# Attention and FFN block on 8 cores: every pair's shift rows transposed in place and copied by ScalarE, exponents three ticks closer to the maxima

### Which function is being tuned?

```python
def attn(x, wq, bq, wk, bk, wv, bv, wo, bo, rel_bias):      # called on layernorm(x)
    q, k, v = proj(wq, bq), proj(wk, bk), proj(wv, bv)       # heads x 512 x 8
    scores = einsum('bhqd,bhkd->bhqk', q, k) / sqrt(8)
    bias = rel_bias[bucket(key - query)]                     # constant but for a band
    p = softmax(scores + bias)
    return einsum('bhqk,bhkd->bhqd', p, v).merge_heads() @ wo.T + bo
def ffn(x, W_r, W_k, W_v, mu_r, mu_k):                       # called on layernorm(x)
    x_prev = x shifted by one position
    r = sigmoid(mix(x, x_prev, mu_r) @ W_r.T)
    k = relu(mix(x, x_prev, mu_k) @ W_k.T) ** 2
    return r * (k @ W_v.T)
x = x + attn(layernorm(x)); x = x + ffn(layernorm(x))
```

### What does the change do?

All pairs are transposed straight to their partitions, in eight small matmuls. ScalarE copies the two sides (one instruction for each) of pairs 0 to 6, and of pair 7 side 0, with VectorE taking the other. `shift_rows` and its DMAs are gone. Exponent unit e starts at tick 14 + 2e, where it was at 15, 17, 19 and 21 for the first four and at 17 + 2e from then on. The fillers of ticks 12 and 14 go; the projection of the bias moves from tick 14 to 12. The loads of stacks 5 to 7 wait for 4, 8 and 12 exponent units, the loads of the output and FFN weights for 16; GpSimd prepares the FFN weights after pair 5's split, not pair 3's.

```diff
-SHIFT_LAG, LOADED_LAG, EXP_LAG = 4, 4, 9
-DIRECT_PAIRS = (0, 1, PAIRS - 1)
-FIRST_LOADED = 2
-FIRST_EXPS = (15, 17, 19, 21)
+SHIFT_LAG, EXP_LAG = 4, 6
...
-SELECT_TICK, V_TICK, PROJ_BIAS_TICK = 2, 6, 14
+SELECT_TICK, V_TICK, PROJ_BIAS_TICK = 2, 6, 12
...
-            sp.dma_start(wo_packed[:, :, :], wo_rows).then_inc(wo_loaded, 16)
-            sp.dma_start(w_sb[:, FR:FV + 1, :], weights[:, FR:FV + 1, :]).then_inc(ffn_loaded, 16)
             for t in range(2):
                 sp.wait_ge(image_written[t], 16 * PARTS)
 
-            for p in range(FIRST_LOADED, PAIRS - 1):
-                if p + FIRST_PAIRS < PAIRS:
-                    load_stacks(p + FIRST_PAIRS)
-                load_shift(p)
-                if p == 5:
-                    sp.wait_ge(o_packed_zeroed, 1)
-                    pack_output(0)
-            pack_output(1)
+            for p in range(2 * FIRST_PAIRS, PAIRS):
+                if p > 2 * FIRST_PAIRS:
+                    sp.wait_ge(exped, NB * (p - 2 * FIRST_PAIRS))
+                load_stacks(p)
+            sp.wait_ge(exped, NB * FIRST_HEADS)
+            sp.dma_start(w_sb[:, FR:FV + 1, :], weights[:, FR:FV + 1, :]).then_inc(ffn_loaded, 16)
+            sp.dma_start(wo_packed[:, :, :], wo_rows).then_inc(wo_loaded, 16)
+            sp.wait_ge(o_packed_zeroed, 1)
+            for g in range(PACKED_GROUPS):
+                pack_output(g)
...
             def exp_scores(e, a):
                 p, kb = e // NB, e % NB
-                if kb == 0 and p in DIRECT_PAIRS:
-
-                    pe.wait_ge(shift_placed, 2 * DIRECT_PAIRS.index(p) + a + 1)
-                elif kb == 0 and a == 0:
-
-                    pe.wait_ge(shift_loaded[p % 2], 32 * ((p - FIRST_LOADED) // 2 + 1))
+                if kb == 0:
+                    pe.wait_ge(shift_placed[a], p + 1)
...
-                if 1 <= t < FIRST_EXPS[0] and t not in SELECT_TICKS and t not in V_TICKS:
+                if 1 <= t < TILES + EXP_LAG and t not in SELECT_TICKS and t not in V_TICKS and t != PROJ_BIAS_TICK:
                     keep_warm_chunks(spare_bank)
...
-                if p in DIRECT_PAIRS:
+                if p is not None:
                     transpose_shift_rows(p)
-                elif p is not None:
-                    transpose_shift(p)
...
+            def place_shift(p, a):
+                rows = slice(SIDE * a, SIDE * a + SHIFTS)
+                act.wait_ge(rows_transposed, 2 * p + a + 1)
+                nc.scalar.activation(q_stack[rows, p, :], turn_bank("shift", p)[rows, :], ACT.Copy
+                                     ).then_inc(shift_placed[a], 1)
...
                 e = exp_unit_at(t - 1)
-                if p in DIRECT_PAIRS[:-1]:
-                    place_shift(p)
+                if p is not None:
+                    for a in range(2 if p < PAIRS - 1 else 1):
+                        place_shift(p, a)
                 if e is not None:
                     exponentials(e)
...
-                if p == 3:
+                if p == 5:
                     prepare_ffn_weights()
```

More of the change, by code:

```diff
@@ L260, in attention_ffn_program @@
         shift_parts = [sb(f"shift_parts{n}", [P, 2, 2, NB], BF16) for n in range(2)]
-        shift_rows = [sb(f"shift_rows{n}", [4 * NB, P], BF16) for n in range(2)]
         probs = [sb(f"probs{n}", [P, 2, 2, NB, LEN]) for n in range(2)]
@@ L337, in attention_ffn_program @@
         max_scored, maxed = sem("max_scored"), sem("maxed")
-        shift_split, shift_transposed, shift_copied = sem("shift_split"), sem("shift_transposed"), sem("shift_copied")
-        shift_loaded = [sem(f"shift_loaded{n}") for n in range(2)]
-        rows_transposed, shift_placed = sem("rows_transposed"), sem("shift_placed")
+        shift_split, rows_transposed = sem("shift_split"), sem("rows_transposed")
+        shift_placed = [sem(f"shift_placed{a}") for a in range(2)]
         exp_scored, exped = sem("exp_scored"), sem("exped")
@@ L359, in shift_pair_at @@
             for p in range(PAIRS):
-                if t == TILES * (p + 1) - 1 + (SHIFT_LAG if p in DIRECT_PAIRS else LOADED_LAG):
+                if t == TILES * (p + 1) - 1 + SHIFT_LAG:
                     return p
@@ L364, in exp_unit_at @@
         def exp_unit_at(t):
-            if t in FIRST_EXPS:
-                return FIRST_EXPS.index(t)
             e, odd = divmod(t - TILES - EXP_LAG, 2)
-            return e if not odd and len(FIRST_EXPS) <= e < EXP_UNITS else None
+            return e if not odd and 0 <= e < EXP_UNITS else None
         def pv_unit_at(t):
@@ L458, in load_stacks @@
                                  ).then_inc(stacks_loaded[p], 16)
[L460 to L465, removed]
             def pack_output(g):
@@ L573, in wait_turn @@
                         pe.wait_ge(maxed, m + 1)
-                    elif m in DIRECT_PAIRS:
-                        pe.wait_ge(shift_placed, 2 * DIRECT_PAIRS.index(m) + 2)
-                    else:
-                        pe.wait_ge(shift_copied, m - FIRST_LOADED + 1)
+                    else:
+                        for a in range(2):
+                            pe.wait_ge(shift_placed[a], m + 1)
             def max_scores(n):
@@ L806, in _ @@
                     p_v(*pv)
-            pe.wait_ge(shift_placed, 2 * len(DIRECT_PAIRS))
+            for a in range(2):
+                pe.wait_ge(shift_placed[a], PAIRS)
             pe.wait_ge(wo_loaded, 16)
@@ L943, in _ @@
                 p = shift_pair_at(t)
-                if p is not None and p not in DIRECT_PAIRS:
-                    copy_shift(p)
                 if t == V_TICKS[-1]:
@@ L1141, in _ @@
                     fill_control(FIRST_PAIRS + t)
[L1144 to L1149, removed]
+                if shift_pair_at(t) == PAIRS - 1:
+                    p = PAIRS - 1
+                    rows = slice(SIDE, SIDE + SHIFTS)
+                    dve.wait_ge(rows_transposed, 2 * p + 2)
+                    nc.vector.tensor_copy(q_stack[rows, p, :], turn_bank("shift", p)[rows, :]).then_inc(shift_placed[1], 1)
                 if normed_group_at(t, 1) == LAST - 1:
@@ L1240, in split_shift @@
                 pool.wait_ge(maxed, TILES * (p + 1))
-                if p - 2 in DIRECT_PAIRS:
+                if p >= 2:
                     pool.wait_ge(rows_transposed, 2 * (p - 2) + 2)
-                elif p > 2:
-                    pool.wait_ge(shift_transposed, p - 2 - FIRST_LOADED + 1)
                 link(nc.gpsimd.tensor_copy(shift_parts[n][:, :, 0, :], maxes[n][:, :, :]))
```

### What did one profiled run look like?

How to read it: one execution, slowest core, us unless ns; L and a number is a source line. 1 busy time by engine, 2 the same in 40 slices (tenths; PEclk the granted TensorE clock), 3 DMA queues, 4 the chain that set the end, 5 groups by cost and what they waited for, 6 DMA issues and landing times.

```text
span 94.6 us, 3979 instructions; the slowest of 8 cores (90.6 to 94.6 us)
## 1 busy us (share of the span) xinstructions
PE 84.7 (89%) x1752; PEld 40.5 (43%) x1752; DVE 68.7 (73%) x162; ACT 51.9 (55%) x83; POOL 16.6 (18%) x38
## 2 busy tenths in 40 slices
PE   6993998999999949999998999999999799999920
PEld 2243532235345416235354353443434356855910
DVE  0486799998778987348879999799932904885660
ACT  1556752220527954517769586796779980058700
POOL 7800005401003510002701050010410050000000
PEclk9999999999999995569999999999999999999997
DMA  2981442417854830020012030010001000000003
GB/s 28 185 230 16 111 97 79 109 42 172 199 110 77 241 77 7 1 84 7 7 25 71 2 90 0 12 31 1 8 13 22 0 7 0 0 0 0 7 3 111
DMA packets 6593, 5.40 MB, mean 57 GB/s; under 512 B 2683, under 2 KB 6320, under 8 KB 6576
## 3 DMA queue, kind: packets, MB, share of 16 engines
q1 hardware_dynamic: 6240, 4.94, 21.6%
q10 hardware_dynamic: 336, 0.20, 0.8%
HBM read 3.52 MB, written 1.47 MB: 53 GB/s over the span
## 4 chain that ended last, share of the span: by engine, by line
PE 67%; DVE 15%; DMA 6%; issue 4%; ACT 3%; SPq 2%; DVEq 0%
PE ps_out L690 16%; PE ps_max L598 13%; DVE maxes L1047 10%; PE ps_exp L650 6%; DMA fc_sb<-fconst 6%; PE ps_exp L665 6%; PE ps_max L613 3%; PE ps_exp L537 2%; PE ps_max L690 2%; PE ps_exp L542 2%; PE ps_max L831 2%; PE ps_max L729 2%; PE ps_out L788 2%; PE ps_exp L548 2%; PE ps_max L699 2%
## 5 line engine op out<-in xcount | busy, mean ns | idle before, releaser
L1047 DVE TENSOR_REDUCE maxes<-ps_max 128x1 f32<-128x512 f32 x64 | 41.7, 684 | 7.8 <-PE ps_max L613 6.5
L871 ACT ACTIVATE probs<-ps_exp 128x1024 f32<-128x1024 f32 x32 | 32.4, 1025 | 13.3 <-PE ps_exp L665 12.9
L598 PE MATMUL ps_max<-stack 59*32 59x512 bf16 x256 | 25.4, 402 | 1.5 <-DVE maxes L1047 0.8
L650 PE MATMUL ps_exp<-stack 59*32 59x512 bf16 x256 | 21.2, 401 | 0.5 <-ACT probs L871 0.5
L665 PE MATMUL ps_exp<-band_tab,bc_bits 64*32 64x128 bf16 (+4 forms) x512 | 21.2, 247 | 0.0
L613 PE MATMUL ps_max<-band_tab,bc_bits 64*32 64x128 bf16 (+4 forms) x256 | 17.6, 247 | 1.3 <-issue 1.3
L690 PE MATMUL ps_out<-probs,v_sb 128*32 128x256 f32 (+1 forms) x200 | 18.0, 433 | 0.0
L598 PEld LDWEIGHTS ps_max<-stack 59*32 59x32 bf16 x256 | 6.8, 92 | 16.7 <-issue 7.3
L665 PEld LDWEIGHTS ps_exp<-band_tab,bc_bits 64*32 64x32 bf16 x512 | 11.2, 95 | 2.8 <-issue 0.4
L650 PEld LDWEIGHTS ps_exp<-stack 59*32 59x32 bf16 x256 | 6.6, 94 | 5.4 <-issue 2.7
L613 PEld LDWEIGHTS ps_max<-band_tab,bc_bits 64*32 64x32 bf16 x256 | 7.5, 93 | 1.6 <-issue 1.6
(11 more groups left out here) (132 smaller groups left out, 104.8 us busy)
## 6 DMA issues: line engine op xcount, KB each, us to landing
stack<-image SPq DMA_DIRECT2D x12, 96.0 KB, 2.6
image<-parts SPq DMA_DIRECT2D x2, 192.0 KB, 3.3
band_tab<-band_line_dram SPq DMA_DIRECT2D x4, 90.0 KB, 3.8
bc_bits<-bconst SPq DMA_DIRECT2D x1, 304.0 KB, 5.8
w_sb<-weights SPq DMA_DIRECT2D x2, 128.0 KB, 4.1
image<-parts SPq DMA_DIRECT2D x4, 64.0 KB, 2.0
image<-parts SPq DMA_DIRECT2D x2, 128.0 KB, 3.1
y<-y_sb SPq DMA_DIRECT2D x2, 128.0 KB, 2.0
```

What stands on the lines that cost most here:

```text
L598: pe.matmul(turn_bank("max", n)[c * CHUNK:(c + 1) * CHUNK, :], q_stack[side, p, first:first + CHUNK], k_stack[side, p, :], start=True, sto ...
L650: pe.matmul(ps_exp[e % 2][c * CHUNK:(c + 1) * CHUNK, a, :], k_stack[side, p, first:first + CHUNK], q_stack[side, p, :], start=True, stop=F ...
L871: nc.scalar.activation(probs[g % 2][:, p % 2, :, kb, :], ps_exp[e % 2][:, :, :], ACT.Exp).then_inc(exped, 1)
L1047: nc.vector.tensor_reduce(maxes[p % 2][:, a, qb:qb + 1], turn_bank("max", n), mybir.AxisListType.X, ALU.max).then_inc(maxed, 1)
```

### What were the times without the change?

| | |
|---|---|
| Time, median of 3 runs | 97.32 us (95.11 to 97.44) |
| Profiled execution: time, span of its slowest core | 96.36 us, 94.6 us |
| Spans of the 8 cores | 90.6 to 94.6 us |
| Busy share of the span: PE, DVE, ACT, POOL | 89%, 73%, 55%, 18% |
| Busy from 50 to 60 us: PE, DVE, ACT | 9.71, 9.41, 7.58 us |
| Granted TensorE clock, slowest core, 36 to 40 us; 50 to 80 us | 0.50; 1.00 |
| Chain that ended last: PE, DVE, DMA, issue, ACT | 67%, 15%, 6%, 4%, 3% |

### What happened to the run time?

New time over old: 1.025, so slower.

| | before | after |
|---|---|---|
| Time, median of 4 runs | 96.62 us (95.11 to 97.44) | 97.88 us (97.43 to 98.39) |
| Ratio after / before | | 1.025, 95% interval 1.013 to 1.037 |
| Spans of the 8 cores, profiled execution | 90.6 to 94.6 us | 93.5 to 95.2 us |
| First max tile's scores to first output projection ("the loop"), by core | 62.3 to 65.8 us, median 62.9 | 65.2 to 65.4 us |

What follows compares the result with a forecast made beforehand. Interleaved ticks from about 40 to 68 us were taken as bound by nearly full TensorE and VectorE. Terms -1.6, -0.6, -1.2, +0.6 and +1.5 sum to -1.3, giving 96.0 us, between 93.2 and 99.0.

Steps and rivals of the forecast that it cites:

- Three ticks less of tail, -1.6 us: Behind the last max tile: exponent units start three ticks earlier, so three ticks of 0.546 us fewer are left, -1.6 us.
- Two fillers gone, -0.6 us: Ahead of the first exponents: two filler groups of 0.36 us each go; VectorE follows closely, so about -0.6 us.
- The wait of 1.35 us at 34 us mostly gone, -1.2 us: TensorE's unexplained wait at 34.33 us, in a transfer-heavy stretch, mostly goes as weight loads move later, -1.2 us.
- Transposes and dense ticks, +0.6 us: Five pairs' eight-matmul transposes take 0.22 us for 0.15; three more ticks run at about 0.755 us, not 0.68: +0.6 us.
- Copies, about 0.3 us for each of five pairs, +1.5 us: ScalarE's 1.20 us copies ahead of exponent units delay later scores; about 0.3 us for pairs 2 to 6 each, +1.5 us.
- the way to the other side that was named: Stall of about 1.2 us behind every pair's copies not absorbed: up to 5 us, about 99.5 us; slower by over 2%: 0.22.

### Why the direction was wrong

Forecast was a slight gain of 1.3 us, from 97.3 to 96.0 us, with 93.2 to 99.0. The kernel after took 97.88 us, 2.5% or 2.4 us more than comparable runs of the kernel before: inside the range, on the other side of no change. The loop of ticks, from the first max tile's scores to the output projection, grew by 3.0 us on undisturbed cores (those without a longer wait near 34 us and the lower TensorE clock behind it), 62.3 to 65.3. That the time still fell inside the range is owed to the width of the range and not to the sum.

**The main cause.** ScalarE now copies each pair's shift rows in two instructions of 2 x 512, 1.20 us, ahead of an exponential, where one copy of 16 x 128 took 0.27. TensorE waits for exponentials in order, so behind the copies of pairs 3 and 5 the chain that ended last has a stretch of 4.6 and 4.7 us that only ScalarE leads (45.54 to 50.15 us and 59.12 to 63.80 us). With the copies cut to two columns the loop of ticks fell from 65.3 to 63.4 us, and from 64.3 to 61.5 with the order of sides swapped as well; one extra copy of the same size for each of six pairs lengthened it by 2.5 us. So the copies' width costs 1.9 to 2.8 us of loop; the parts of the loop ahead of the tail lost 4.35 us in all. The short lag belongs to this cause: with the wide copies kept but the exponents back at nine ticks of lag, the stretch from pair 3's to pair 7's transposes took 24.60 us (23.65 before), and at six ticks, with the sides in the right order, 26.07.

**The second cause, missing from the forecast.** The new start, 14 + 2e in place of 17 + 2e, is not only three ticks earlier but on the other parity. Max tiles alternate between the two halves of TensorE's rows with the tick, and an exponent unit begins on side 0. On odd ticks its first scores ran beside the max tile of side 1 and added 0.01 us; on even ticks they stand behind a tile of side 0 and all eight take 0.21 us. With the order of sides swapped within the unit, and nothing else, the loop took 64.3 us for 65.3 on four cores (64.8 to 65.4 on the other four), and 61.5 for 63.4 with the copies cut. The two causes hide each other in part: repaired together they gave 3.8 us. The Trainium skill, "TensorEngine Tiling (Array Packing)", section Key Properties, says that different tiles can load weights and multiply in parallel; the rows of odd ticks agree with it (0.01 us), and those of even ticks show the time when both use the same half (0.21 us).

Step by step:

- *Three ticks less of tail, -1.6 us.* Right in mechanism and near in size: from the last pair's transposes to the output projection it took 9.90 us before, 8.60 after, and 8.32, 1.6 less, with the copies cut.
- *Two fillers gone, -0.6 us.* Not seen. From pair 0's to pair 3's transposes the kernel before took 17.52 us, and the kernel after with sides swapped and copies cut 17.77. These ticks were not taken apart further.
- *The wait of 1.35 us at 34 us mostly gone, -1.2 us.* Right for the cores that had it, and a wait of that size is absent there from all cores after. With only the output and FFN weight loads (and GpSimd's work on them) moved in the kernel before, it fell to 0.44 us on every core. But its gain is on the disturbed cores alone: the two undisturbed cores of the kernel before had loops of 62.3 us, the most disturbed one 65.8 us. Since the time is that of the slowest core, this is probably why it rose by 2.4 us and not by 3.
- *Transposes and dense ticks, +0.6 us.* Not separated. With both causes above repaired, the parts ahead of the tail still took 0.8 us more than before (41.97 for 41.17 us), where the forecast had this term and the fillers' gain cancel each other. With wide copies and direct transposes at the old nine ticks of lag the loop was about 63.3 us, 1.0 more than before, and that includes the copies' cost at that lag.
- *Copies, about 0.3 us for each of five pairs, +1.5 us.* This is the step that failed by size: 1.9 to 2.8 us. The delay was seen, and the way to the other side that was named, a stall that isn't absorbed, is the one that came, at about half of its 5 us. It was discounted because VectorE had stayed fed behind pair 1's copies. But those stood ahead of p_v, where TensorE was busy only 5.27 of the 6 us from 30 to 36 (core 0). From 50 to 60 us TensorE and VectorE were busy 9.7 and 9.4 of ten microseconds, and hardly anything was there to absorb it. Nor is it the same share for each pair: ScalarE leads the chain behind the copies of pairs 3, 5 and 7 and not behind those of 2, 4 and 6.
- *The lost overlap of the sides* was no term of the sum at all: 1.0 to 1.9 us.

Added up for an undisturbed core: the tail -1.6, the wait nothing, fillers and transposes together +0.8, and copies and sides together +3.8, where the forecast had +1.5 for the copies and nothing for the sides. That gives the measured +3.0 us of loop.

### What carries over to other kernels?

Before a small copy is put ahead of an instruction on an engine with average room, follow the ring it stands in (here scores, exponential, next scores into the same bank) and ask whether that ring has room at that tick. In a queue with 24% idle, cutting 11 copies from 0.59 to about 0.18 us, 4.5 us of work, gave back 1.9 to 2.8 us, and six more copies of 0.59 us, 3.5 us of work, cost 2.5. When a software pipeline is shifted, check the parity: which half of the matrix engine, which bank and which buffer each neighbour uses at the new distance. And compare cores that ran undisturbed: in the profiled executions the span of the slowest core grew by only 0.6 us (94.6 to 95.2), the loop of an undisturbed core by 3.0.

### What did the runs show that was not expected?

- In these traces a copy on ScalarE costs by columns, not rows: 2 x 512 took 0.587 us, a 128 x 512 one 0.60, 16 x 128 0.27, 2 x 2 about 0.18 (0.35 for two). Sixteen rows of 128 hold the same numbers as two copies of 2 x 512 at less than a quarter of the time.
- The order of the two sides alone decides whether a unit's first four 512-column matmuls add 0.01 us to the chain behind the max tile's, or stand in a row of eight that takes 0.21 us.
- The kernel after was strikingly even: 65.24 to 65.36 us of loop on eight cores, where the kernel before had 62.3 to 65.8. With only the weight loads moved away from 28 us, the kernel before was as even up to pair 3's transposes (28.75 us on every core). That is not the whole of it: the kernel after with only its sides swapped, and the same transfers, had loops of 64.3 to 65.4 us.
